# Order of small steps in two layers: node list before block table, attention exponential before weight copies, fewer clock keepers

## The chip, the core and the metric

The kernel runs on one core of a Trainium2 chip. TensorE (PE) multiplies, VectorE (DVE), ScalarE (ACT) and GpSimd (POOL) do the elementwise work, SyncE (SP) issues most DMAs. The metric is device time in microseconds for one execution of the whole program, lower is better. Each engine runs its own instructions in program order, and semaphores order the engines among each other.

## The reference

Eight layers over 625 nodes of 256 features and 10000 edges: four times a graph layer and a feed-forward layer, each `x = x + layer(layernorm(x))`. The two that the change touches are the third feed-forward layer, a mixture of 16 experts with two chosen for each node, and the last layer, attention over 64 slices in 8 heads:

```python
# third feed-forward layer
gate_logits = x @ gate_w + gate_b
topk_vals, topk_idx = top_k(gate_logits, 2)
topk_w = softmax(topk_vals)
h = relu(einsum('bsh,ehf->bsef', x, w1) + b1)          # 16 experts, 256 -> 512
expert_out = einsum('bsef,efh->bseh', h, w2) + b2      # 512 -> 256
y = x + sum(topk_w * expert_out[topk_idx])
return layer_norm(y)
# last layer
fx_mid, x_mid = heads(x @ W_fx + b_fx), heads(x @ W_x + b_x)
slice_weights = softmax((x_mid @ W_slice + b_slice) / temp)
slice_token = einsum('bhnc,bhng->bhgc', fx_mid, slice_weights) / (slice_norm + 1e-5)
q, k, v = slice_token @ W_q, slice_token @ W_k, slice_token @ W_v
attn = softmax(q k^T * D**-0.5)
out_x = einsum('bhgc,bhng->bhnc', attn @ v, slice_weights)
return out_x @ W_out + b_out
```

## The kernel before

Each layer is one block: the engines' streams of a layer are written one after the other as functions, and at the end of the block the engines meet. The 625 nodes lie as 5 tiles of 125. A layer opens with a normalisation: VectorE takes means and variances, GpSimd the reciprocal root, VectorE writes the normalised tiles `xn` (L196), TensorE turns them (`norm_tensor`, L212, ten transposes), ScalarE copies them to `xnT` (L218, L220). `keep_clock(nc, m, n)` (L991) issues n products of 128x512 whose result nobody reads. In float32 each such product shows as two matmul records. The third expert layer and the last layer open with three of them, ahead of the transposes, and the last layer has one more inside its attention (L2352).

**Third expert layer, `l2_ffn`.** TensorE makes the gate scores (L1353), VectorE picks two experts for each node and gives each (node, expert) a seat in blocks of 128 rows, where a block belongs to one expert. TensorE then makes the node list, which node sits in which seat (L1958, signal `who_made`), while VectorE makes the block table: which expert each block has and how many blocks are used (L1885 to L1898, signal `tables`). VectorE then turns the node list into integers (L1900, L1901, signal `who`) and makes the gate weights (L1903 to L1908). GpSimd waits for `nodes`, `who` and `tables`, loads the number of used blocks into a register (L1764) and gathers the rows of block 0 and block 1 (`fetch`, L1770); each later gather waits until TensorE has turned the block that used its buffer two before. The first eleven gathers need no register; those behind them stand under a condition on the number of blocks. SyncE waits for `tables`, reads a table word and issues the expert's weights, two transfers of 512 KB for each block, into two sets of buffers (L1750). TensorE turns block 0 (L1965), enters the loop over blocks and for each does the first layer (L1976, 16 records), turns the next block (L1965), and does the second layer (L1986, 8 records). ScalarE applies the bias and relu and stores the results (L1811, L1814); VectorE copies turned blocks and results out of PSUM (L1913, L1923). Then the results are gathered back (L1789) and added up. 17 blocks are used.

**Last layer, `l3_ffn`.** After the normalisation come logits, slice weights `sw`, tokens, q, k, v and the attention's raw values (L2341). From there TensorE turns the slice weights in four pairs of heads (L2348, five transposes a pair, the same two PSUM banks each time, so a pair waits until ScalarE has copied the one before, L2240), then the attention (L2355), makes its products with v (L2361, 16 records), with the output weights (L2366, 8 records, `pw`) and with the turned slice weights (L2372). ScalarE's order is: the four pairs of copies, the attention's exponential (L2242), the copies of the turned attention (L2244), of the v products (L2250), and of `pw` (L2253). VectorE prepares the exponential (L2287, L2288) and divides by its sum (L2290 to L2292).

Of the kernel before, what the change touches and what calls it, by code (L numbers as in the profile page):

```python
# [11 lines left out]
ALU = mybir.AluOpType  # L12
# [1645 lines left out]
def l2_ffn(nc, m, A, slices):  # L1658
# [4 lines left out]
    NE, NB = 16, 26  # L1663
    with ExitStack() as ctx:
        st = Stage(nc, ctx, "l2f")
        s, sb = st.sem, st.sb
# [89 lines left out]
        def _(pool):  # L1756
# [5 lines left out]
            pool.wait_ge(s("who"), 1)  # L1762
            pool.wait_ge(s("tables"), 1)
            blocks_used = pool.value_load(total_i[0:1, 0:1], min_val=1, max_val=NB)  # L1764
            SURE = 2 * N // P
# [14 lines left out]
            for b in range(SURE + 1):  # L1780
                fetch(b)
            fetch_from(SURE + 1)
            for h in range(2):
# [37 lines left out]
        def _(dve):  # L1821
# [59 lines left out]
            for j in range(2):  # L1881
# [4 lines left out]
                                             end[0:1, :].unsqueeze(1).to_broadcast([1, NB, NE]), ALU.is_ge))  # L1886
            steps.do(nc.vector.tensor_reduce(owner[:, :], after[:, :, :], AX.X, ALU.add))
            steps(nc.vector.tensor_scalar(info[:, :], owner[:, :], float(NE - 1), None, ALU.min))
            steps.do(nc.vector.tensor_scalar(owner[:, :], owner[:, :], NE - 0.5, None, ALU.is_lt))
# [8 lines left out]
            steps.do(nc.vector.tensor_copy(uses_i[:, :], uses[:, :]), s("tables"))  # L1898
            dve.wait_ge(s("who_made"), 1)
            steps.do(nc.vector.tensor_scalar(who[:, :], m.ps[:, 3, 0:NB + 1], -1.0, 0.0, ALU.add, ALU.max))  # L1900
            steps(nc.vector.tensor_copy(who_i[:, :], who[:, :]), s("who"))  # L1901
            dve.wait_ge(s("exp_out"), 1)
# [38 lines left out]
        def _(pe):  # L1941
            st.credit(pe, *[f"{n}{h}" for n in ("x_turned", "h_made0", "h_made1", "y_made") for h in range(2)])
            keep_clock(nc, m, 3)
            norm_tensor(nc, m, pe, st)
# [25 lines left out]
            def block_work(i, h, e):  # L1970
# [17 lines left out]
                ins.then_inc(s(f"y_made{h}"), 1)  # L1988

            for_blocks(pe, block_work)  # L1990
            pe.wait_ge(s("blocks_over"), 1)
# [196 lines left out]
def l3_ffn(nc, m, A, slices):  # L2188
    NH, D, G = 8, 64, 64
    SCALE = D ** -0.5  # L2190
    with ExitStack() as ctx:
# [29 lines left out]
        @block.scalar  # L2221
        def _(act):
            norm_scalar(nc, m, act, st)
            for t in range(NT):
                act.wait_ge(s("sw_in"), t + 1)
                nc.scalar.activation(sw[:, t, :, :], sw[:, t, :, :], ACT.Exp).then_inc(s("sw_exp"), 1)
            for c in range(KC):
                act.wait_ge(s("z_made"), c + 1)
                nc.scalar.activation(zT[:, c, :], m.ps[:, c, :], ACT.Copy).then_inc(s("zT"), 1)
            for j in range(2):  # L2230
                act.wait_ge(s("qk_made"), j + 1)
                nc.scalar.activation((qT, kT)[j][:, :], m.ps[0:D, 2 + j, :], ACT.Copy).then_inc(s("qk"), 1)
            act.wait_ge(s("v_made"), 1)
            nc.scalar.activation(v[:, :, :], m.ps[0:G, 4, :].rearrange("p (h d) -> p h d", h=NH), ACT.Copy).then_inc(s("v"), 1)

            for j in range(NH // 2):
                for n in range(2):
                    act.wait_ge(s("sw_turned"), 2 * j + n + 1)
                    a, b = ((0, 4 * TP), (4 * TP, N))[n]
                    nc.scalar.activation(swT[:, j, a:b], m.ps[:, 6 + n, 0:b - a], ACT.Copy).then_inc(s("swT"), 1)  # L2240
            act.wait_ge(s("at_in"), 1)
            nc.scalar.activation(at[:, :, :], at[:, :, :], ACT.Exp, scale=SCALE).then_inc(s("at_exp"), 1)  # L2242
            act.wait_ge(s("atT_made"), 1)
            nc.scalar.activation(atT[:, :, :], m.ps[0:G, 0, :].rearrange("p (h d) -> p h d", h=NH), ACT.Copy).then_inc(s("atT"), 1)  # L2244
            act.wait_ge(s("osT_made"), 1)
            act.wait_ge(s("osT_clear"), 1)
            for r in range(2):
                rows = slice(r * D, (r + 1) * D)
                heads = m.ps[rows, 1, :].rearrange("p (j r g) -> p j r g", r=2, g=G)
                nc.scalar.activation(osT[rows, :, rows], heads[:, :, r, :], ACT.Copy).then_inc(s("osT"), 1)  # L2250
            for j in range(NH // 2):
                act.wait_ge(s("pw_made"), j + 1)
                nc.scalar.activation(pw[:, j, :], m.ps[:, 2 + j, 0:C], ACT.Copy).then_inc(s("pw"), 1)  # L2253
# [45 lines left out]
        def _(pe):  # L2299
            keep_clock(nc, m, 3)  # L2300
            norm_tensor(nc, m, pe, st)
# [40 lines left out]
            ins.then_inc(s("att_made"), 1)  # L2342
            for j in range(NH // 2):
                for t in range(NT):
# [5 lines left out]
                    if t >= 3:  # L2350
                        ins.then_inc(s("sw_turned"), 1)
            keep_clock(nc, m, 1, bank=0)  # L2352
            pe.wait_ge(s("at"), 1)
# [5 lines left out]
            for h in range(NH):  # L2359
                pair = v[:, h // 2 * 2:h // 2 * 2 + 2, :].rearrange("p r d -> p (r d)")  # L2360
                ins = nc.tensor.matmul(m.ps[:, 1, h * G:(h + 1) * G], pair, atT[:, h, :], start=True, stop=True)  # L2361
            ins.then_inc(s("osT_made"), 1)
            pe.wait_ge(s("osT"), 2)
            pe.wait_ge(slices.sem("wout"), 16)
# [136 lines left out]
```

## Time and profile before

| | |
|---|---|
| three runs | 918.96, 932.89 and 917.11 us, median 918.96 |
| the profiled execution | 917.52 us |
| its span, first to last instruction | 915.7 us |
| busy in the span | PE 725.0 us, DVE 427.5, POOL 275.6, ACT 197.4 |
| mean granted clock of TensorE | 0.838 of full |

The span is what the profile's times are counted in; 1.8 us of the execution lie around it. Busy times are sums over the whole span and tell little about what a stretch waits for, so the rows further down are of single stretches. A row of the timeline is an instruction, or several alike merged: start, length, engine, line, what is written and read, and in brackets the idle time of the engine ahead of it and what ended that.

### The profile page before, as it was taken

How to read it: one execution, taken by the hardware profiler on the slowest of the kernel's cores; microseconds unless marked ns; L12 is line 12 of the kernel's file. 1: busy time of each engine (PE TensorE's matmuls, PEld its weight loads, DVE VectorE, ACT ScalarE, POOL GpSimd, SP SyncE). 2: the span in 40 equal slices, each digit the busy share in tenths (PEclk: the TensorE clock that was granted, in tenths of full speed). 3: DMA queues.
4: the chain of work that ended last, by engine and by line, in shares of the span. 5: the costliest groups of instructions: out<-in, count | busy, mean ns of one | idle time of the engine just before them, and what ended most of it. 6: DMA issues, size and time to landing. Idle time of an engine off the chain costs nothing. (4 is left out here: it accounts for less than half of the span.)

```text
span 915.7 us, 11725 instructions
## 1 busy us (share of the span) xinstructions
PE 725.0 (79%) x3152; PEld 499.2 (55%) x3153; DVE 427.5 (47%) x1192; ACT 197.4 (22%) x426; POOL 275.6 (30%) x247
## 2 busy tenths in 40 slices
PE   4889989898269377579869999785448997678977
PEld 2554434376248277557647777553347775443354
DVE  6867957562587745343332111614521115645410
ACT  4730000032122000056423444010012221101120
POOL 3888884000100288788240000101022216100000
PEclk8989999989569655579879999897569995798958
DMA  5979997099038233333121210100659972000001
GB/s 126 182 235 200 178 194 145 2 161 174 3 118 175 58 83 86 84 86 81 37 81 55 62 57 23 30 1 20 231 159 298 286 231 63 24 1 0 1 0 29
DMA packets 68705, 92.87 MB, mean 101 GB/s; under 512 B 23998, under 2 KB 53829, under 8 KB 67697
## 3 DMA queue, kind: packets, MB, share of 16 engines
q1 hardware_dynamic: 41710, 58.39, 26.4%
q0 software_dynamic: 22912, 26.42, 12.3%
q10 hardware_dynamic: 4026, 7.36, 2.4%
q8 instruction: 27, 0.44, 0.2%
q14 instruction: 30, 0.25, 0.1%
HBM read 83.71 MB, written 8.26 MB: 100 GB/s over the span
## 5 line engine op out<-in xcount | busy, mean ns | idle before, releaser
L1056 POOL DMA_INDIRECT l1g_G<-l_nodes,srci x80 | 101.7, 1271 | 30.4 <-issue 24.1
L564 PE MATMUL ps<-l0e_msg,l0e_oh 125*125 125x512 f32 x192 | 89.7, 614 | 3.0 <-DVE l0e_msg L494 2.5
L564 PEld LDWEIGHTS ps<-l0e_msg,l0e_oh 125*125 125x125 f32 x192 | 35.2, 192 | 48.0 <-issue 48.0
L1211 PE MATMUL ps<-l1g_wg,er_flat 125*125 125x257 f32 x192 | 49.7, 406 | 8.9 <-ACT l1g_wg L1075 6.1
L1342 DVE SCALAR_TENSOR_TENSOR l1f_acc<-ps,l1f_gate,l1f_acc 125x256 f32<-125x256 f32 x40 | 19.4, 484 | 73.6 <-PE ps L1314 73.6
L1331 ACT ACTIVATE l1f_h<-ps,l1f_coefs 128x313 f32<-128x313 f32 (+1 forms) x64 | 39.2, 613 | 57.8 <-PE ps L1318 57.8
L363 POOL DMA_INDIRECT mask_s<-l_nodes,srci x32 | 43.6, 1362 | 9.7 <-issue 9.7
L1211 PEld LDWEIGHTS ps<-l1g_wg,er_flat 125*125 125x125 f32 x192 | 36.1, 197 | 15.5 <-issue 10.0
L1770 POOL DMA_INDIRECT l2f_xb<-l_nodes,l2f_who_i x18 | 17.2, 955 | 87.5 <-PE ps L1965 59.8
L1976 PE MATMUL ps<-l2f_xT,l2f_w 128*128 128x128 f32 x272 | 35.8, 288 | 4.5 <-issue 2.8
L1199 PE MATMUL ps<-l1g_at,ident 80*125 80x125 f32 x160 | 34.8, 420 | 5.2 <-DVE l1g_tick L1144 4.7
L1976 PEld LDWEIGHTS ps<-l2f_xT,l2f_w 128*128 128x128 f32 x272 | 33.8, 200 | 8.8 <-issue 7.5
L1318 PE MATMUL ps<-xnT,l1f_w 128*128 128x312 f32 (+1 forms) x128 | 37.2, 452 | 1.0 <-ACT xnT L220 1.0
L1199 PEld LDWEIGHTS ps<-l1g_at,ident 80*125 80x125 f32 x160 | 33.9, 331 | 6.1 <-DVE l1g_tick L1144 5.3
L1811 ACT ACTIVATE l2f_hT<-ps,cols 128x128 f32<-128x128 f32 x68 | 19.7, 368 | 79.6 <-PE ps L1976 75.5
L363 POOL DMA_INDIRECT er_flat<-l_nodes,srci x24 | 31.5, 1314 | 14.2 <-issue 14.2
L1986 PE MATMUL ps<-l2f_w,l2f_hT 128*128 128x256 f32 x136 | 33.5, 390 | 2.3 <-ACT l2f_hT L1811 1.5
L1314 PE MATMUL ps<-l1f_w,l1f_h 128*125 128x256 f32 x160 | 35.2, 379 | 0.0
L1318 PE MATMUL ps<-l1f_h,l1f_w 128*128 128x312 f32 (+1 forms) x128 | 34.4, 427 | 0.0
L1075 ACT ACTIVATE l1g_wg<-l1g_G,l1g_w 125x256 f32<-125x256 f32 x80 | 33.8, 493 | 0.1
L1153 DVE TENSOR_TENSOR er_flat<-iota,dst 125x500 f32 x24 | 16.4, 682 | 36.8 <-PE ps L1001 30.5
L1532 POOL TENSOR_SCALAR l2g_dinv<-deg 125x5 f32<-125x5 f32 x1 | 0.2, 243 | 109.8 <-remote 109.8
(500 smaller groups left out, 1401.1 us busy)
## 6 DMA issues: line engine op xcount, KB each, us to landing
l2f_w<-in_l2f_w SPq DMA_DIRECT2D x34, 512.0 KB, 5.0
er_flat<-in_edge_attr SPq DMA_DIRECT2D x20, 480.0 KB
l1f_w<-in_l1f_w SPq DMA_DIRECT2D x24, 256.0 KB, 2.7
er_flat<-in_edge_attr SPq DMA_DIRECT2D x4, 1200.0 KB
er_flat<-end_rows SPq DMA_DIRECT2D x2, 2343.8 KB
l_results<-l2f_empty SPq DMA_DIRECT2D x1, 3328.0 KB, 14.1
mask_s<-end_rows SPq DMA_DIRECT2D x1, 2343.8 KB
l_results<-l2f_yb ACTq DMA_DIRECT2D x17, 128.0 KB, 4.7
```

The lines of the kernel that those rows point to most:

```text
L363: pool.indirect_dma_start(out=xg[b][:, u, :], out_offset=None, in_=table, in_offset=bass.IndirectOffsetOnAxis(ap=m.srci[:, 4 * q + u:4 * q ...
L564: nc.tensor.matmul(m.ps[0:TP, bass.ds(tile, 1), :].rearrange("p b c -> p (b c)"), oh[b][:, u, k * TP:(k + 1) * TP], msg[b][:, u, :, :].rea ...
L1056: pool.indirect_dma_start(out=G[:, e, :], out_offset=None, in_=table, in_offset=bass.IndirectOffsetOnAxis(ap=m.srci[:, e:e + 1], axis=0),) ...
L1075: ins = nc.scalar.activation(wg[h][:, u, 0:C], G[:, 4 * q + u, :], ACT.Copy, scale=w[:, 4 * q + u:4 * q + u + 1])
L1199: ins = nc.tensor.matmul(arow[c % 3][:, u // 4, u % 4 * TP:(u % 4 + 1) * TP], m.ident[0:ET, e:e + 1].to_broadcast([ET, TP]), at[:, :], sta ...
L1211: nc.tensor.matmul(m.ps[0:TP, bass.ds(tile, 1), 0:C + 1].rearrange("p b c -> p (b c)"), oh[:, h, u, k * TP:(k + 1) * TP], wg[h][:, u, :], ...
L1314: ins = nc.tensor.matmul(m.ps[0:TP, k % 8, 0:C], src[:, j, part * TP:(part + 1) * TP], w[:, j, :], start=j == 0, stop=j == kin - 1)
L1318: ins = nc.tensor.matmul(m.ps[:, k % 8, 0:b - a], w[:, j, c * P:(c + 1) * P], src[:, j, a:b], start=j == 0, stop=j == kin - 1)
L1331: nc.scalar.activation(hT[layer][e][:, c, a:b], m.ps[:, k % 8, 0:b - a], ACT.Relu, bias=bias, scale=scale)\
L1811: nc.scalar.activation(hT[h][:, c, :], m.ps[:, 2 + c // 2 * 2 + h, (c % 2) * P:(c % 2 + 1) * P], ACT.Relu, bias=m.col("L2_ffn_b1")[:, bass ...
L1976: ins = nc.tensor.matmul(m.ps[:, 2 + c // 2 * 2 + h, (c % 2) * P:(c % 2 + 1) * P], w1[h][:, (k * 4 + c) * P:(k * 4 + c + 1) * P], xT[h][:, ...
L1986: ins = nc.tensor.matmul(m.ps[:, 6 + h, 0:C], hT[h][:, c, :], w2[h][:, c * C:(c + 1) * C], start=c == 0, stop=c == 3)
```

## The change

In `l2_ffn`, GpSimd's wait for `tables` and its register load move from ahead of the first gather to behind the second. VectorE's wait for `who_made` and its two operations for the node list move from behind the block table to a place after its second step. TensorE gets a wait for `tables` between its first turn and the loop. The opening's clock keepers go from 3 to 1.

In `l3_ffn`, the opening's keepers go from 3 to 2 and the one inside the attention goes. ScalarE's exponential stands behind the first of four pairs of copies, and the fourth pair's turns on TensorE and its copies on ScalarE stand behind the products with v.

```diff
@@ l2_ffn, gpsimd
             pool.wait_ge(s("who"), 1)
-            pool.wait_ge(s("tables"), 1)
-            blocks_used = pool.value_load(total_i[0:1, 0:1], min_val=1, max_val=NB)
...
             for b in range(SURE + 1):
                 fetch(b)
+                if b == 1:
+                    pool.wait_ge(s("tables"), 1)
+                    blocks_used = pool.value_load(total_i[0:1, 0:1], min_val=1, max_val=NB)
@@ l2_ffn, vector
             steps.do(nc.vector.tensor_reduce(owner[:, :], after[:, :, :], AX.X, ALU.add))
+            dve.wait_ge(s("who_made"), 1)
+            steps.do(nc.vector.tensor_scalar(who[:, :], m.ps[:, 3, 0:NB + 1], -1.0, 0.0, ALU.add, ALU.max))
+            steps(nc.vector.tensor_copy(who_i[:, :], who[:, :]), s("who"))
             steps(nc.vector.tensor_scalar(info[:, :], owner[:, :], float(NE - 1), None, ALU.min))
...
             steps.do(nc.vector.tensor_copy(uses_i[:, :], uses[:, :]), s("tables"))
-            dve.wait_ge(s("who_made"), 1)
-            steps.do(nc.vector.tensor_scalar(who[:, :], m.ps[:, 3, 0:NB + 1], -1.0, 0.0, ALU.add, ALU.max))
-            steps(nc.vector.tensor_copy(who_i[:, :], who[:, :]), s("who"))
@@ l2_ffn, tensor
-            keep_clock(nc, m, 3)
+            keep_clock(nc, m, 1)
...
+            pe.wait_ge(s("tables"), 1)
             for_blocks(pe, block_work)
@@ l3_ffn, scalar
-            for j in range(NH // 2):
+            def weights_turned(j):
                 for n in range(2):
                     act.wait_ge(s("sw_turned"), 2 * j + n + 1)
                     a, b = ((0, 4 * TP), (4 * TP, N))[n]
                     nc.scalar.activation(swT[:, j, a:b], m.ps[:, 6 + n, 0:b - a], ACT.Copy).then_inc(s("swT"), 1)
+
+            weights_turned(0)
             act.wait_ge(s("at_in"), 1)
             nc.scalar.activation(at[:, :, :], at[:, :, :], ACT.Exp, scale=SCALE).then_inc(s("at_exp"), 1)
+            for j in range(1, 3):
+                weights_turned(j)
             act.wait_ge(s("atT_made"), 1)
...
                 nc.scalar.activation(osT[rows, :, rows], heads[:, :, r, :], ACT.Copy).then_inc(s("osT"), 1)
+            weights_turned(3)
@@ l3_ffn, tensor
-            keep_clock(nc, m, 3)
+            keep_clock(nc, m, 2)
...
-            for j in range(NH // 2):
+
+            def turn_weights(j):
...
-            keep_clock(nc, m, 1, bank=0)
+
+            for j in range(3):
+                turn_weights(j)
             pe.wait_ge(s("at"), 1)
...
             ins.then_inc(s("osT_made"), 1)
+            turn_weights(3)
             pe.wait_ge(s("osT"), 2)
```

## Rows read from the trace of the kernel before

**Rows 1.** Timeline, opening of the third expert layer.

```profile
638.54 5.36 PE L995 MATMUL ps<-iota,ident 128*128 128x512 f32 x6 [7.27 <-issue]
...
640.31 1.71 DVE L196 TENSOR_SCALAR xn<-x,mv,rstd 125x256 f32<-125x256 f32 x5 [1.64 <-POOL rstd L203]
...
644.78 1.07 ACT L218 ACTIVATE xnT<-ps 128x500 f32<-128x500 f32 x2 [17.34 <-PE ps L212]
```

**Rows 2.** Busy time by stretch: PE, PEld, DVE, ACT, POOL, granted clock, DMA share, GB/s.

```profile
646.10:647.10 1.00, 0.92 (x9) 0.93 (x9) 0.00 (x0) 0.02 (x1) 0.00 (x0) 0.99 1.08 375
658.00:662.00 4.00, 0.00 (x0) 0.00 (x0) 3.66 (x15) 0.00 (x0) 0.00 (x0) 0.50 0.00 0
700.00:710.00 10.00, 9.21 (x59) 7.89 (x57) 1.70 (x4) 2.29 (x8) 1.97 (x3) 1.00 0.96 301
886.00:887.00 1.00, 0.29 (x1) 0.00 (x0) 0.93 (x3) 0.00 (x0) 0.00 (x0) 1.00 0.00 0
```

**Rows 3.** Timeline, third expert layer from the tables into the loop.

```profile
663.04 0.44 PE L1958 MATMUL ps<-l2f_which,l2f_seat 125*128 125x27 f16 x10 [6.58 <-DVE l2f_which L1882]
663.51 0.57 DVE L1887 TENSOR_REDUCE l2f_owner<-l2f_after 1x26 f32<-1x416 f32 x1
...
665.44 0.16 DVE L1898 CAST l2f_uses_i<-l2f_uses 1x2 int32<-1x2 f32 x1
...
665.85 0.18 DVE L1901 CAST l2f_who_i<-l2f_who 128x27 int32<-128x27 f32 x1
...
667.10 36.53 SPq L1750 DMA_DIRECT2D l2f_w<-in_l2f_w  x15
...
667.68 1.12 POOL L1770 DMA_INDIRECT l2f_xb<-l_nodes,l2f_who_i  x1 [27.41 <-issue]
...
675.74 0.69 PE L1965 MATMUL ps<-ident,l2f_xb 128*128 128x128 f32 x2 [12.25 <-DMA l2f_xb<-l_nodes,l2f_who_i]
...
676.70 0.94 POOL L1770 DMA_INDIRECT l2f_xb<-l_nodes,l2f_who_i  x1 [6.64 <-PE ps L1965]
...
677.15 3.78 PE L1976 MATMUL ps<-l2f_xT,l2f_w 128*128 128x128 f32 x16 [0.72 <-DVE l2f_xT L1913]
...
682.91 1.95 PE L1976 MATMUL ps<-l2f_xT,l2f_w 128*128 128x128 f32 x16
```

**Rows 4.** From issue to landing: first four weight transfers (L1750), then third gather (L1770).

```profile
DMA to landing us min/median/max: 3.3/6.3/9.0
DMA to landing us min/median/max: 2.7/2.7/2.7
```

**Rows 5.** Timeline, last layer, the step that makes the exponential's input.

```profile
878.93 0.68 DVE L2288 TENSOR_TENSOR l3f_at<-ps,l3f_amx 64x512 f32<-64x512 f32 x1
```

**Rows 6.** Chain that ended last, in order of time: start, length, what (last layer).

```profile
884.56 0.75 ACT l3f_swT L2240 x2
885.31 0.52 ACT l3f_at L2242
...
887.53 0.65 PE ps L2355 x8
...
888.85 3.19 PE ps L2361 x16
...
892.90 3.64 PE ps L2366 x8
```

**Rows 7.** Groups by line and shape, last layer: weight loads of the turns.

```profile
L2348 PEld LDWEIGHTS ps<-ident,l3f_sw 125*128 125x128 f32 x20 | 3.7, 218 | 2.7 <-ACT l3f_swT L2240 2.6
```

**Rows 8.** Instructions of line 1789: shortest, median and longest in ns.

```profile
L1789 POOL DMA_INDIRECT l2f_yg<-l_results,l2f_slot_i x10: 1184/1204/3149, 758.9 to 774.6; - x10
```

**Rows 9.** Timeline, opening of the last layer.

```profile
827.39 4.80 PE L995 MATMUL ps<-iota,ident 128*128 128x512 f32 x6 [8.38 <-PEq L2108]
...
829.65 1.71 DVE L196 TENSOR_SCALAR xn<-x,mv,rstd 125x256 f32<-125x256 f32 x5 [1.82 <-POOL rstd L203]
...
833.08 1.07 ACT L218 ACTIVATE xnT<-ps 128x500 f32<-128x500 f32 x2 [13.65 <-PE ps L212]
```

## The prediction, made before the changed kernel was run

> **What bounds the kernel now.** The page of the profile shows TensorE as the busiest engine and its granted clock swinging between its two levels (1.2 and 2.4 GHz). The layers run one after the other with a barrier between, so I price each edit in its own stretch: time gained on the path of a stretch is gained by the kernel. After the page I read the chain of waits, then timelines of the stretches that the diff touches. In each the reader is to look for the thing that comes last.
>
> *Opening of the third expert layer* [rows 1]. The six records of the three clock keepers run from 638.54 to 643.90. The five normalised tiles begin at 640.31 and take 0.34 us each, so the last is ready at 642.02, but TensorE turns them only after the keepers. ScalarE gets them at 644.78, and the scores begin near 646.2 [rows 2].
>
> *From the tables to the first product* [rows 3]. VectorE finishes the block table (signal "tables") at 665.60 and the node list ("who") at 666.03. GpSimd waits for both, loads one word into a register and issues the first gather at 667.68. TensorE gets it at 675.74, 8.1 us later, and makes the first product at 677.15. The first weights, issued at 667.10, had landed after 3.3 us [rows 4], at 670.4: the gather is what comes last. It travels among four weight transfers of 512 KB. In the four microseconds from 658 the DMA engines moved nothing [rows 2], and the third gather, alone on the queues, landed in 2.7 us [rows 4]. Later in the loop TensorE is busy 9.2 of 10 us at full clock [rows 2] and each weight buffer is refilled when its last user is done. Nothing there waits for an absolute time: a loop that starts earlier ends earlier.
>
> *Last layer, attention* [rows 5, 6]. The exponential's input is ready at 879.61, but ScalarE first copies four pairs of turned weights. The pairs begin 1.77 us apart, from 879.24 to 884.56, and the exponential stands in the chain at 885.31. From there the work is serial through the 8 products that end at 896.54.
>
> **Opening: keepers 3 to 1.** Six records took 5.36 us, 0.89 each; two of them end at 640.3. From then the tiles pace TensorE. A turn at half clock takes about 0.22 us (20 weight loads of 218 ns [rows 7]), so eight turns from 640.7 end at 642.5 and ScalarE starts 2.2 us earlier. Against this, the scores had full clock for their first 0.92 us [rows 2], which at half would cost 0.8. Gain 1.4; bounds 0.5 (slower turns) and 2.8 (the clock does rise).
>
> **Tables: node list first.** All in times of before. The products behind the node list begin at 663.04 and take 0.44; VectorE reaches its new wait at 664.08, so that wait is free. The two operations then end at 664.52. They take 0.43 in all, by which "tables" moves to 666.03, and SyncE and ScalarE, which wait for it, move too: first weights issued at 667.5, landed at 670.8. VectorE's later work keeps its time, since the sum is the same.
>
> GpSimd's third gather begins 0.27 us after the turn that frees it (676.43 to 676.70), so I let the first begin 0.3 to 0.5 after the list, at 665.0, and land 2.7 later, at 667.7. TensorE turns it (0.69) and VectorE copies (0.43), done by 669.0. TensorE's new wait on "tables" is long over and its loop entry, with a table word to load, took at most the 0.7 us between the turns' end and the first product; both hide in the 1.8 us before the weights are there. First product 670.85 instead of 677.15: 6.3 us.
>
> The second gather leaves near 666.4. Behind it stand the moved wait and the register load: of the 1.65 us from 666.03 to 667.68, 1.3 beyond the usual delay. So the third gather goes near 668.9, where TensorE would allow it at 668.4. Nobody needs it until the second block is in work, some 4 us later: free. But it now travels in the weight burst. Of the first four weights the last landed 9.0 us after its issue at 669.2 [rows 4], with two gathers among them; only one is now. The second block wants the third weights 5.76 us after the first product (682.91 less 677.15), at 676.6, where the last landed at 678.2, or 678.6 with the shift. So a stall lies between 0 and 2.0; I take 0.3, since the third weights are ahead of the last and one gather less is among them. Gain 6.0. Upper bound 6.3. Lower: the first gather still needs 8.1 us from 665.0, gain 2.7.
>
> A rule speaks against this part. First the row: of ten gathers of results one held GpSimd 3.15 us where 1.20 is usual [rows 8]. Held up so by 1.95, the first gather lands at 669.7, the copy ends at 671.0 and the first product loses 0.2 us. The Trainium skill, page "SBUF — State Buffer", section "Who interferes with whom", says that GpSimd can't write the descriptors of its DMAs while a VectorE operation holds the port pair that they share. The moved gathers fall among VectorE's short table operations, so by it they lose at most a few tenths each, and the sum stays within 0.2 of what it is.
>
> **Last layer, opening: keepers 3 to 2** [rows 9]. Six records took 4.80; four at 0.80 to 0.89 end near 830.8 instead of 832.19. The last tile is ready at 831.36. Eight turns from 830.9, paced by tiles, end near 832.1 against 833.08 now. Gain 1.0, upper bound 1.4. Lower: the turns run at half clock too (eight at 0.22 from 831.2, gain 0.1) and so do 1.6 us of the logits behind them, the time of the two keeper records that go, which costs 0.8: net -0.7.
>
> **Last layer, attention.** Exponential from 879.9 to 880.5 (a pair's 0.75 plus 0.52 from 879.24 [rows 6]); the turns of the next pair last until 881.0, so it is hidden. VectorE's three steps took from 885.83 to 887.48, 1.65: now 882.2. Pairs 1 and 2 keep their times: turns until 882.95, copies until 883.54. TensorE turns the attention from 882.97 at half clock, 0.95 instead of 0.65. ScalarE's copy ends at 884.6, the 16 products (3.19 with the first half microsecond at full clock, 3.4 at half) at 888.0, ScalarE's two copies (0.8) at 888.8. TensorE meanwhile turns pair 3, 888.0 to 889.3. That is 0.5 us past the copies: so much of the hidden work comes back. The 8 products, 3.64 before and 3.8 wholly at half, end at 893.1 instead of 896.54. Gain 3.4. The keeper that goes ended at 886.3, before its successor at 887.53 was ready to start, so its own time was covered; it may have bought the full clock seen from 886 [rows 2], whose loss is in the figures (0.3, 0.2 and 0.2). Lower bound 2.2, if the output products behind them lose full clock for 2.4 us, two thirds of what the 8 products had at half (my choice); upper 4.5, if full clock comes 2.2 us earlier.
>
> **Sum.** 1.4 + 6.0 + 1.0 + 3.4 = 11.8 us. The profiled execution took 917.52 (span 915.7 and 1.8 around it), so 905.7. The three runs shown have a median of 918.96 and a lowest of 917.11; I give 906. All lower bounds: 0.5 + 2.7 - 0.7 + 2.2 = 4.7, so 912.8. All upper: 2.8 + 6.3 + 1.4 + 4.5 = 15.0, so 902.5.
>
> **Rivals.**
> *The gather stays late* (0.18). Held until the weight burst begins, it shares the engines with it and lands after 8 us as now; this part gains 0 to 2.7, the kernel takes 909.0 to 911.7. For it: the 3.15 us row. Against: 1.8 us of slack before the weights.
> *The clock comes later* (0.10). Fewer keepers and, in the last layer, the lower bounds of both parts: 2.9 lost of 4.4, and 0.9 in the expert layer: 906 + 3.8 is 910. For it: full clock at 886 came right after a keeper. Against: four keeper records remain in the last opening, with dense products behind them.
> *More comes* (0.07). Where moved work meets full clock, the 8 products lose up to 1.8 us, and so does the first block's first layer (3.78 against 1.95 [rows 3]). On the upper sum that gives 899 to 901.
> *Slower than before* (0.03). The expert loop, started in pieces by waits for weights, stays at half clock. A block pays 1.8 in its first layer and about as much in its second, whose 8 products have the shape of the 8 above: 3.6 us. From 3.3 blocks on the 11.8 are gone; all 17 would give 967. Against: full clock now comes within 5.8 us of the first product and stays [rows 2, 3].
> The forecast itself has 0.62.
>
> **Numbers.** About 2% (18.4 us) is what a measurement of this kernel can tell from no change. Under 900.6: 0.07. Over 937.3, nine blocks at half: 0.02. Within: 0.91. The range 901 to 913 holds the forecast, both middle rivals and the bounds of the sum.
>
> **What would show it.** The first gather landing in 3 us, ahead of the weights; the first product about 5 us after "tables" (now 11.6) and waiting for weights; the exponential right behind the first pair of copies; TensorE turning pair 3 between the 16 and the 8 products; the 8 products ending 13.5 us after the exponential's input (now 16.9). The forecast would be wrong with a gather 8 us under way, half clock in the loop, or a stall above 2 us before the second block.

## The result, and the profile after

Eleven runs of the changed kernel have a median of 916.66 us (907.27 to 923.94); eleven of the kernel before 922.97 us (917.11 to 932.89). The ratio is 0.9921, with a 95% interval of 0.9891 to 0.9950: of 922.97 us that is a gain of 7.3 us (4.6 to 10.1), less than the 2% that would be called faster. The ratio leaves out one run of each kernel, 923.94 and 932.89, which the chip executed in a slower state, so it is not the quotient of the two medians. 906 was forecast, with a range of 901 to 913: the measured median lies 3.7 us above the range and 10.7 above the value. The profiled execution took 916.89 us, where the one before took 917.52. So by the two profiles almost nothing was gained, and the first task is to see why.

Timeline of the changed kernel, third expert layer, in the order of [rows 1] and [rows 3]; the columns are those of the rows before.

```profile
646.39 2.05 PE L995 MATMUL ps<-iota,ident 128*128 128x512 f32 x2 [7.27 <-issue]
...
648.16 1.70 DVE L196 TENSOR_SCALAR xn<-x,mv,rstd 125x256 f32<-125x256 f32 x5 [1.64 <-POOL rstd L203]
...
650.26 1.07 ACT L218 ACTIVATE xnT<-ps 128x500 f32<-128x500 f32 x2 [17.28 <-PE ps L212]
...
651.65 3.02 PE L1353 MATMUL ps<-l2f_wr,xnT 128*125 128x16 f32 x20 [1.21 <-ACT xnT L220]
...
669.25 0.18 DVE L1891 CAST l2f_who_i<-l2f_who 128x27 int32<-128x27 f32 x1
...
670.25 1.12 POOL L1768 DMA_INDIRECT l2f_xb<-l_nodes,l2f_who_i  x1 [22.12 <-DVE l2f_who_i L1891]
...
670.65 0.16 DVE L1902 CAST l2f_uses_i<-l2f_uses 1x2 int32<-1x2 f32 x1
...
671.68 0.95 POOL L1768 DMA_INDIRECT l2f_xb<-l_nodes,l2f_who_i  x1 [0.31 <-issue]
...
672.32 25.00 SPq L1750 DMA_DIRECT2D l2f_w<-in_l2f_w  x11
...
674.05 0.69 PE L1966 MATMUL ps<-ident,l2f_xb 128*128 128x128 f32 x2 [5.66 <-DMA l2f_xb<-l_nodes,l2f_who_i]
...
675.01 0.94 POOL L1768 DMA_INDIRECT l2f_xb<-l_nodes,l2f_who_i  x1 [2.39 <-PE ps L1966]
...
679.11 3.78 PE L1977 MATMUL ps<-l2f_xT,l2f_w 128*128 128x128 f32 x16 [4.37 <-DMA l2f_w<-in_l2f_w]
...
685.22 1.95 PE L1977 MATMUL ps<-l2f_xT,l2f_w 128*128 128x128 f32 x16
```

Three things are to be seen. First, the keepers start at 646.39, where before they started at 638.54. No instruction ahead of them differs, so 7.85 us of the comparison of the two profiles belong to neither kernel. In fourteen profiles of this study that start lies between 638.54 and 654.74, and the profile of before had the earliest of all. Second, the order of the list and the tables is as described: the first gather goes out before the tables end, and TensorE gets its rows 3.8 us later (8.1 before). Third, the first product then waits 4.37 us more, for its *weights*: 8.3 us from the end of the tables (670.81) to 679.11, where before there were 11.55. About 5 were forecast.

From issue to landing in the changed kernel, first weights and then the second gather; the first weights of before took 3.3 [rows 4].

```profile
DMA to landing us min/median/max: 6.7/6.7/6.7
DMA to landing us min/median/max: 6.4/6.4/6.4
```

What the core's DMA engines moved, in GB/s for each quarter of a microsecond: the kernel before from 666 to 676 us, then the changed one from 670 to 680.

```profile
GB/s 0 0 0 0 0 0 0 0 82 180 213 360 377 377 426 393 442 360 360 360 197 33 49 66 82 66 66 164 328 246 213 213 229 311 377 246 377 410 377 229
```

```profile
GB/s 0 0 0 0 0 0 0 0 98 98 115 82 66 164 33 49 49 82 66 33 164 180 82 197 197 262 279 328 344 344 459 393 426 459 360 459 393 426 459 377
```

Before, the weights (issued at 667.10) flowed at 360 to 440 GB/s from 668.75 on; a hole of 33 to 82 GB/s came at 671.25, some 0.8 us after the first weights were in (670.4). In the changed kernel the hole stands ahead: from the weights' issue at 672.32 until 676.25 less than 200 GB/s flow, mostly 33 to 115. And the engines aren't idle in it. Busy time by stretch, columns as in [rows 2], three stretches of the changed kernel and then the hole of before:

```profile
671.00:673.00 2.00, 0.00 (x0) 0.00 (x0) 1.10 (x6) 0.00 (x0) 1.32 (x2) 0.50 0.25 49
673.00:676.00 3.00, 0.69 (x2) 0.29 (x2) 0.42 (x1) 0.00 (x0) 0.94 (x1) 0.50 0.75 97
676.00:681.00 5.00, 1.89 (x9) 1.89 (x10) 0.00 (x0) 0.00 (x0) 0.00 (x0) 0.50 0.94 369
```

```profile
671.25:672.75 1.50, 0.00 (x0) 0.00 (x0) 0.00 (x0) 0.00 (x0) 0.00 (x0) 0.50 0.21 60
```

At a busy share of 0.75 they move 97 GB/s, at 0.94 they move 369. The hole of before is another thing: the engines are busy only 0.21 of it. What keeps them busy in the changed kernel's hole is seen by queue, from 673 to 676 us (packets, MB, share of the 16 engines' time; `software_dynamic` is the queue of GpSimd's gathers, `hardware_dynamic` that of the weights):

```profile
q0 software_dynamic: 50, 0.14, 54.8%
q1 hardware_dynamic: 36, 0.15, 20.0%
```

The gathers' packets hold the engines for over half of the hole, the weights' for a fifth.

The last layer: its opening (as [rows 9]), then the chain of the attention (as [rows 6]).

```profile
829.64 3.75 PE L995 MATMUL ps<-iota,ident 128*128 128x512 f32 x4 [8.38 <-PEq L2110]
...
834.67 1.07 ACT L218 ACTIVATE xnT<-ps 128x500 f32<-128x500 f32 x2 [12.99 <-PE ps L212]
...
882.00 0.68 DVE L2295 TENSOR_TENSOR l3f_at<-ps,l3f_amx 64x512 f32<-64x512 f32 x1
882.30 0.76 ACT L2242 ACTIVATE l3f_swT<-ps 128x500 f32<-128x500 f32 x2 [2.14 <-PE ps L2356]
...
882.94 0.62 ACT L2246 ACTIVATE l3f_at<-l3f_at 64x512 f32<-64x512 f32 x1
```

```profile
884.72 1.30 PE ps L2356 x5
886.02 1.00 PE ps L2365 x8
...
887.69 3.67 PE ps L2371 x16
891.36 1.24 PE ps L2356 x5
892.60 3.24 PE ps L2377 x8
```

The exponential stands right behind the first pair, the last pair's turns (L2356) between the 16 and the 8 products, and the 8 products end at 895.84, 13.2 us after the exponential's input (882.68); 16.9 before.

To leave out what lies upstream, I count from the keepers of the expert layer to the span's end: 277.16 us before, 268.61 after. The change is worth 8.55 us between these two profiles, against 11.8 forecast. All in us; "scores on VectorE" is its first step on the gate scores, and "token products" are TensorE's products that make the tokens, up to the first product for q:

| stretch | before | after | gained | forecast |
|---|---|---|---|---|
| keepers to scores on VectorE | 11.25 | 8.32 | 2.93 | 1.4 |
| scores to end of tables | 15.81 | 16.10 | -0.29 | in the next |
| end of tables to first product | 11.55 | 8.30 | 3.25 | 6.0 |
| first product to last layer's keepers | 150.24 | 150.53 | -0.29 | in the one above |
| keepers to first logits, last layer | 7.08 | 6.43 | 0.65 | 1.0 |
| token products | 6.39 | 7.86 | -1.47 | 0 |
| exponential's input to output products | 17.39 | 13.62 | 3.77 | 3.4 |

The stretches left out of the table agree within 0.01 us.

### The profile page after: what moved, and what is told of

It is laid out like the page before. It is cut to its first block and busy times, and to the rows that moved or that the text cites. A ratio compares the mean times of both kernels' runs of the same rounds, so it can differ in the third digit from the quotient of the medians.

```text
span 915.0 us, 11710 instructions
## 1 busy us (share of the span) xinstructions
PE 728.6 (80%) x3144; PEld 502.1 (55%) x3145; DVE 428.1 (47%) x1192; ACT 197.3 (22%) x426; POOL 275.1 (30%) x247
## 5 line engine op out<-in xcount | busy, mean ns | idle before, releaser
L564 PE MATMUL ps<-l0e_msg,l0e_oh 125*125 125x512 f32 x192 | 93.0, 633 | 3.4 <-DVE l0e_msg L494 2.7
L363 POOL DMA_INDIRECT count<-l_nodes,srci x24 | 30.9, 1286 | 7.3 <-issue 7.3
```

The lines of the kernel that those rows point to most:

```text
L363: pool.indirect_dma_start(out=xg[b][:, u, :], out_offset=None, in_=table, in_offset=bass.IndirectOffsetOnAxis(ap=m.srci[:, 4 * q + u:4 * q ...
L564: nc.tensor.matmul(m.ps[0:TP, bass.ds(tile, 1), :].rearrange("p b c -> p (b c)"), oh[b][:, u, k * TP:(k + 1) * TP], msg[b][:, u, :, :].rea ...
```

## The experiments

**The parts alone.** Which part has the gain, and do the parts disturb one another? Three kernels start from the one before and take one part each: `list_only` the moves around the node list and the tables, `attn_only` the last layer's attention with its keeper, `keepers_only` the fewer keepers of the two openings.

```diff
@@ list_only, vector
+            dve.wait_ge(s("who_made"), 1)
...
@@ list_only, gpsimd
-            pool.wait_ge(s("tables"), 1)
...
+                if b == 1:
+                    pool.wait_ge(s("tables"), 1)
...
@@ list_only, tensor
+            pe.wait_ge(s("tables"), 1)
@@ keepers_only, l2_ffn
-            keep_clock(nc, m, 3)
+            keep_clock(nc, m, 1)
@@ keepers_only, l3_ffn
-            keep_clock(nc, m, 3)
+            keep_clock(nc, m, 2)
```

> The kernel before with the node-list part alone: list made ahead of the table, gathers ahead of GpSimd's wait for the tables. All keepers and the last layer as before. Theory A (gather and weights in each other's way): the second gather is still under way when the first weights are issued, as in the changed kernel, so the first weights land 6 to 7.5 us after issue instead of 3.3, and the first product stands 8.3 us after the table's end (before 11.55; changed 8.30). Gain of the stretch about 3 us, kernel time about 3 us (0.3%) less. Theory B (the slow weights of the changed kernel were chance or came from its earlier place behind the clearing of the results): first weights land in 3.3 to 4 us, first product 4.8 to 5.5 us after the table's end, gain 6 us.

> The kernel before with the attention part alone (exponential behind the first pair of copies, fourth pair behind the products with v, no keeper inside); openings with three keepers each. From the exponential's input to the start of the output products: before 17.4 us, changed kernel 13.6. If that gain is the order's alone: 13.4 to 13.9 here, kernel time 3.5 to 3.8 us less. If a part of it was the clock's doing in that one execution, it differs from 13.6 by more than 0.5 with the granted clock.

> The kernel before with only the opening keepers cut, 3 to 1 in the third expert layer and 3 to 2 in the last. From the start of the keepers to the first score operation of VectorE: before 11.25 us, changed 8.32; if full clock comes on the heels of the one keeper again 8.3, if it stays at half until the scores are done 9.5 to 10. Last layer, from the start of the keepers to the first logits: before 7.1, changed 6.4, here 6.4 to 7.0. Sum of both 2 to 3.6 us off the kernel's time. Rival: cutting them costs the full clock later in a dense stretch, then the first block of the expert loop or the first tile of logits takes twice its time (3.8 us more at most each).

Measured: 0.9987 (0.9950 to 1.0025), 0.9973 (0.9934 to 1.0012) and 1.0005 (0.9969 to 1.0040). No interval excludes 1: effects of 2 to 3 us are smaller than what ten runs resolve here, so the traces have to speak. From the expert layer's keepers to the end they give 274.10, 273.67 and 275.06 us against 277.16, that is 3.06, 3.49 and 2.10 gained. Their sum is 8.65 and all together gave 8.55, but that they agree so closely is in part chance. The 8.55 hold a loss of 1.47 in the token products, where the three parts gained 0.07, 0.11 and 0.48; and `keepers_only` lost 1.06 in its last stretch (18.45 instead of 17.39) and 0.71 in the loop, which no keeper of it touches, so 2.10 is a lower figure for the keepers. (Its profiled execution took 931.62 us, 14 more than before's; it reached the keepers only at 654.74, 16 us later.) Stretch by stretch the parts give what the whole gave: 3.4 from the tables to the first product in `list_only` (3.25 in the whole), 3.6 in `attn_only` (3.8), 2.9 and 0.7 in the two openings of `keepers_only` (2.9 and 0.65). In `list_only` the first weights land after 6.5 us, so the moved list alone makes the hole.

**Two gathers in flight.** Theory A: with the list first, both gathers are under way when the weights start, and this holds the weights up. Rival B: the weights are late for another reason (the wake-up from an idle queue, or VectorE's work beside them), and a delayed gather changes nothing. `hold_second` lets the second gather wait for the first weights.

```diff
             for b in range(SURE + 1):
+                if b == 1:
+                    pool.wait_ge(s("w00"), 16)
                 fetch(b)
```

> The changed kernel with one wait more: GpSimd issues the second gather only when the first expert weights have landed. Theory A (second gather and first weights in each other's way): the first weights land 3.3 to 4.0 us after issue instead of 6.7, the first product stands 4.9 to 5.5 us after the table's end instead of 8.30. The second gather then lands 3 to 6 us later, and TensorE wants it 3.8 us after the first product: at most 2 us of the 3.3 won are lost there. Kernel time 1 to 3.4 us below the changed kernel's. Theory B (weights slow for another reason): first weights still 6 us or more, and the kernel 2 to 4 us slower than the changed one by the late gather.

Its timeline, from the first weights to the second turn:

```profile
666.59 25.39 SPq L1750 DMA_DIRECT2D l2f_w<-in_l2f_w  x11
...
670.35 3.77 PE L1979 MATMUL ps<-l2f_xT,l2f_w 128*128 128x128 f32 x16 [1.34 <-DMA l2f_w<-in_l2f_w]
...
670.49 0.95 POOL L1768 DMA_INDIRECT l2f_xb<-l_nodes,l2f_who_i  x1 [4.85 <-DMA l2f_w<-in_l2f_w]
...
676.03 0.69 PE L1968 MATMUL ps<-ident,l2f_xb 128*128 128x128 f32 x2 [1.90 <-DMA l2f_xb<-l_nodes,l2f_who_i]
```

The weights land after 3.6 us and the first product comes 5.27 us after the tables instead of 8.30: A holds, and the 3.0 us that were missing are there. But the kernel isn't faster than the changed one: 0.9934 (0.9899 to 0.9969) against 0.9921. The held gather now travels behind four weight transfers, TensorE gets it 5.5 us after its issue and waits 1.90 for it, and the second block starts 9.57 us after the first instead of 6.11. What the first product gained, the second block gave back; from the end of the tables to the gathering of results it is 90.37 us against 90.27 (89.40 to 90.27 in the four profiles that have the changed kernel's code there).

**Making room for the held gather.** `split_burst` adds a wait on SyncE to `hold_second`: the fourth weights stay behind the second gather.

```diff
+                    if l == 1 and h == 1:
+                        sp.wait_ge(s("xb1"), 16)
```

> The changed kernel with the second gather held until the first weights have landed, and the fourth weight transfer held until that gather has landed. With the second gather held alone, the first product came 5.27 us after the table's end, but the gather took 5.5 us behind four weight transfers and the loop lost 3.1 to 3.3 us of it again. Theory A (the gather lost to the length of the queue ahead of it): with three transfers ahead, it lands about 1.4 us earlier or more (512 KB at the 380 KB per us that the burst moves), so TensorE does not wait for it by more than 0.5 us; first product at 5.3, loop from the first product to the gathers of results 82 to 83 us instead of 85.1; kernel 2 to 3 us below the changed one. Rival: the gather takes 5.5 us however short the queue, or the fourth weights are late: loop at 84.5 us or more, nothing won.

```profile
677.33 0.44 PE L1970 MATMUL ps<-ident,l2f_xb 128*128 128x128 f32 x2 [1.39 <-DMA l2f_xb<-l_nodes,l2f_who_i]
...
685.98 3.13 PE L1981 MATMUL ps<-l2f_xT,l2f_w 128*128 128x128 f32 x16 [2.38 <-DMA l2f_w<-in_l2f_w]
```

0.9967 (0.9922 to 1.0012). Neither the 2 to 3 us under the changed kernel nor a wait below 0.5 us came. The wait for the gather shrank only from 1.90 to 1.39, and a new one came: 2.38 us for the third block's weights. SyncE issues in order, so behind the held fourth transfer stood the fifth. From the tables to the gathering of results: 91.84, the longest of all variants of the changed kernel.

**The weights behind the gathers.** The other way round: the first weights wait until both gathers have landed (`weights_last`), or only the first (`weights_after_first`, with `xb0` in the same line).

```diff
+                    if l == 0 and h == 0:
+                        sp.wait_ge(s("xb1"), 16)
```

> The changed kernel with SyncE issuing the first weights only when the second gather has landed. Theory A (second gather and first weights in each other's way): alone, the second gather lands 3.8 us after issue instead of 6.4, the first weights 3.3 to 3.7 us after theirs instead of 6.7. First product 8.3 to 9.0 us after the table's end, about as in the changed kernel (8.30) though the weights leave 3 us later: the collision costs what avoiding it by order costs. Theory B (the first weights are slow by themselves when issued this soon, whatever the gather does): they still take 6 us or more, first product at 11 us or later.

> The changed kernel with SyncE issuing the first weights only when the first gather has landed; the second gather, issued 1.4 us after the first, is then still about 1.3 us from landing. Theory A1 (it takes two gathers in flight when the weights start; one is harmless, as the third gather, 0.7 us ahead of the weights, was in the run with the weights behind the second gather, where they took 4.0 us): first weights land 3.6 to 4.3 us after issue, first product 7.2 to 8.0 us after the table's end (changed 8.30), table's end to the gathers of results 89 us instead of 90.3. Theory A2 (any gather just ahead of the weights makes the hole): they land after 6 us or more, first product at 9.7 us or later, kernel 1 to 2 us slower than the changed one.

The issue of the first weights and the first product, `weights_last` and then `weights_after_first`:

```profile
671.60 10.83 SPq L1752 DMA_DIRECT2D l2f_w<-in_l2f_w  x6
...
675.75 3.78 PE L1979 MATMUL ps<-l2f_xT,l2f_w 128*128 128x128 f32 x16 [5.15 <-DMA l2f_w<-in_l2f_w]
```

```profile
674.38 7.79 SPq L1752 DMA_DIRECT2D l2f_w<-in_l2f_w  x5
...
677.76 3.78 PE L1979 MATMUL ps<-l2f_xT,l2f_w 128*128 128x128 f32 x16 [2.92 <-DMA l2f_w<-in_l2f_w]
```

In `weights_after_first` the second gather is still under way when the weights start, and they land after 3.2 us. In `weights_last` they land after 4.0, with the third gather issued 0.72 us ahead. So one gather in flight costs up to 0.7 us, and two cost over 3. Weights issued *later* than in the changed kernel are there *earlier*: the first product comes 6.84 us after the tables, not 8.30. `weights_last` pays 9.05 for the wait itself, but keeps all three gathers at 3.7 to 3.8 us, and from the tables to the gathering of results it has 89.94, `weights_after_first` 89.02 (changed kernel: 89.40 to 90.27). So only the second lies below the changed kernel's own spread. One execution of `weights_last` took 913.05 us. `weights_after_first` was timed at 911.62 against 926.14, 0.9822 (0.9752 to 0.9893), on four and seven runs only.

**Both at once.** `two_first` joins what held: the second gather waits for the first weights, and the third and fourth weights wait until that gather has landed.

```diff
+                    if l == 0 and h == 1:
+                        sp.wait_ge(s("xb1"), 16)
...
+                if b == 1:
+                    pool.wait_ge(s("w00"), 16)
                 fetch(b)
```

> The changed kernel with the second gather held until the first weights have landed and the third and fourth weight transfers held until that gather has landed. First product 5.3 us after the table's end as in the other two with a held gather. If the second gather's 5.5 and 4.7 us there came from the weights queued ahead of it, it lands in 3.8 to 4.5 us here and TensorE's turn of the second block waits less than 0.7 us. The second block then waits for the third weights, issued about 9 us after the table's end: it starts at 12.5 to 13.5 (changed kernel 14.4), the third block at 17 to 18.5 (changed 19.0), and the sum from the table's end to the gathers of results is 88.5 to 90 us. Rival: the loop's start is bound by the two megabytes of the first four weights plus three gathers however they are ordered; then the third block again starts at 19 to 20 and the sum is 90 to 91, as in the five orders run so far.

> The same kernel as in the single look before it (second gather held until the first weights have landed, third and fourth weights until that gather has landed), now timed over rounds on the same chip as the changed kernel. In the look the stretch from the table's end to the gathers of results was 87.9 us where the changed kernel has 90.3. If that is systematic, the same stretch gives 87.4 to 88.6 here, and the ratio to the kernel before is 0.002 to 0.003 below the changed kernel's.

> The changed kernel as it is, timed again beside it. Stretch from the table's end to the gathers of results 89.7 to 90.5 us with the first weights landing 6.4 to 7 us after issue again, ratio to the kernel before 0.990 to 0.993. If the slow first weights were chance in the one profile of it, they land in 4 us or less here and the stretch is below 88.5 us.

```profile
671.85 11.02 SPq L1752 DMA_DIRECT2D l2f_w<-in_l2f_w  x6
...
675.71 3.78 PE L1981 MATMUL ps<-l2f_xT,l2f_w 128*128 128x128 f32 x16 [1.45 <-DMA l2f_w<-in_l2f_w]
...
679.28 0.66 PE L1970 MATMUL ps<-ident,l2f_xb 128*128 128x128 f32 x2
...
682.75 1.49 PE L1981 MATMUL ps<-l2f_xT,l2f_w 128*128 128x128 f32 x11 [0.76 <-DMA l2f_w<-in_l2f_w]
```

The first product comes 5.37 us after the tables, TensorE no longer waits for the held gather (the turn has no wait beside it), and 0.76 us for weights is all that is left ahead of the second block (1.14 in its second profile). From the tables to the gathering of results it takes 87.87 and 88.64 us in two profiles, the least of all. Timed side by side, `two_first` has 912.02 us and 0.9866 (0.9813 to 0.9920) in six runs, the changed kernel 916.17 and 0.9924 (0.9891 to 0.9956) in twelve, both against 923.9. The ratios differ by 0.006, where 0.002 to 0.003 was expected. Both intervals exclude 1; that `two_first` beats the changed kernel is likely by the traces, but the two intervals overlap.

**The attention.** `pair_stays` undoes the fourth pair's move and keeps the exponential early; `keeper_back` puts the one keeper back ahead of the attention's turns.

```diff
@@ pair_stays, scalar
-            for j in range(1, 3):
+            for j in range(1, 4):
                 weights_turned(j)
...
-            weights_turned(3)
@@ pair_stays, tensor
-            for j in range(3):
+            for j in range(4):
                 turn_weights(j)
...
-            turn_weights(3)
@@ keeper_back, tensor
+            keep_clock(nc, m, 1, bank=0)
             pe.wait_ge(s("at"), 1)
```

> The changed kernel with the fourth pair of turned weights back ahead of the attention on both engines; the exponential stays behind the first pair. From the exponential's input to the output products: before 17.4 us, changed 13.6. The order of TensorE then gives the attention's turn 1.77 us later (one pair), and 1.3 of pair 3's turns are no longer between the 16 and the 8 products, of which 0.2 us were past ScalarE's copies: 15.2 us. Rival: the exponential's place alone made the gain, then 13.6 to 14.0.

> The changed kernel with the one clock keeper put back inside the attention, behind the third pair's turns. It is two records of 0.85 us at half clock, and the attention to turn is now ready before TensorE is free, so it lies on the path: 13.6 us from the exponential's input to the output products become 15.2 to 15.4. Rival: it brings full clock for the 16 and the 8 products behind it (3.67 and 3.43 us, half of each to win): then 12 to 13.6.

From the exponential's input to the output products `pair_stays` took 15.58 us against 17.39 before and 13.62 after: half of the attention's gain (1.8) is the exponential's place, the other half (2.0) the moved pair. The nine profiles with the changed order have 13.60 to 13.82, `pair_stays` is one profile. `keeper_back` took 14.62. Its keeper, then its 8 products with the output weights, and the same products in the changed kernel:

```profile
889.37 1.92 PE L995 MATMUL ps<-iota,ident 128*128 128x512 f32 x2
...
897.66 2.72 PE L2378 MATMUL ps<-l3w_wout,l3f_osT 128*128 128x256 f32 x8
```

```profile
892.39 3.43 PE L2377 MATMUL ps<-l3w_wout,l3f_osT 128*128 128x256 f32 x8
```

With the exponential early the attention's turns are no longer late, and the keeper stands on the path: 1.7 us. It gives back 0.7 in the 8 products, which reach full clock (2.4 GHz) in their course: granted 0.50 from 897.66 to 898.66, 0.81 from there to 900.40. The 16 products ahead of them stay at 3.67 us. Net it costs 1.0, so taking it out was part of the gain. One execution of each took 921.21 and 921.4 us, which can't show effects of this size.

## Why the prediction was right and wrong

**The base.** The sum was taken from 917.52, the profiled execution's own time. Its own trace shows it to be a quick one: 638.54 us to the third expert layer, the least of fourteen profiles of identical code. Against the median of eleven runs, 922.97, the base was 5.45 us low, about half of the 10.7 by which the value missed. The three runs shown went from 917 to 933; the range had no term for that. This alone decides that the measured median lies outside: on 922.97 the same sum gives 911.2 and the same range reaches 918, while the traced gain of 8.55 on the old base would still give 909.0 where 916.66 was measured.

**Tables: node list first** was forecast at 6.0 and gave 2.7: 3.25, less 0.29 for tables that end later (foreseen at 0.43), less 0.29 in the loop (0.3 foreseen). This is the step of the mechanism that failed, and in it one term: "first weights issued at 667.5, landed at 670.8". The 3.3 us from issue to landing were taken over from a burst that began when the first gather was just being written; with two gathers ahead of it the same transfer took 6.7. The prediction weighed what the weights do to the gathers and not what the gathers do to the weights, and took the second gather's earlier issue for harmless. `hold_second` put the 3.0 us back at the first product, which shows it. The gain still came out at the stated lower bound of 2.7, but by luck: that bound stood for a late gather. The rest of the step held: VectorE's wait was free, the register load and TensorE's table word were hidden, the first gather left 0.8 us after the list (0.3 to 0.5 said) and landed in 3.8 us (2.7 said), both off the path. The stall before the second block was put at 0.3; it starts 6.11 us behind the first instead of 5.76.

**The rule on the shared port.** The Trainium skill, page "SBUF — State Buffer", section "Who interferes with whom", was weighed at a few tenths. The gathers beside VectorE's short table operations kept GpSimd 1.12 and 0.95 us; the same two forms took 1.12 and 0.94 in [rows 3], the first of them with VectorE idle beside it. So none were lost in their lengths; whether the 0.8 us from the list to the first gather hold some, no run separates. The long gather of results came again, one of ten:

```profile
L1790 POOL DMA_INDIRECT l2f_yg<-l_results,l2f_slot_i x10: 1180/1204/3137, 761.1 to 776.7; - x10
```

**Opening of the expert layer**: 1.4 forecast, 2.9 measured, outside its bounds by 0.1. Full clock came in the middle of the turns.

```profile
648.70:649.70 1.00, 1.00 (x5) 0.97 (x6) 1.00 (x4) 0.00 (x0) 0.00 (x0) 0.50 0.88 177
649.70:650.70 1.00, 0.74 (x7) 0.50 (x5) 0.16 (x1) 0.44 (x1) 0.00 (x0) 0.98 0.93 213
```

So the scores' products (L1353) took 3.02 us. In five of the ten other profiles with this opening the clock stayed low and they took 4.38; there the stretch is 10.02 instead of 8.32, a gain of 1.2, which is what the forecast of 1.4 had in mind. The step has two outcomes; the prediction gave one as its number and the other only as its upper bound (2.8).

**Opening of the last layer**: 1.0 forecast, 0.65 measured (0.3 to 0.9 in the other profiles that have this change).

**Attention**: 3.4 forecast, 3.8 measured, the 8 products 13.2 us after the input (13.5 said), and pair three where it was said to be. The second largest term held, step by step, with two small misses that cancel. The 16 products were wholly at half clock (granted 0.50, 1.2 GHz) and took 3.67 us, where 3.4 were allowed; the 8 products took 3.43 (granted 0.55), where 3.8 were said.

**Token products.** Nothing was forecast for them and they took 1.47 us more. The granted clock was 0.99 from 868.0 to 868.2 and 0.50 from there to 869.0, with TensorE busy throughout: the groups of four took 0.45 us ahead of the fall and 0.68 behind. In the kernel before it fell as well, at 868.8, but there only the last of the eight groups was left, where here it was five. Whether the change has a part in it stays open. The three kernels whose last layer opens with three keepers have 6.3 to 6.4 us there; of the eleven profiles with two keepers, three have 5.9 and eight 7.6 to 7.9. No run set out to tell that apart.

**The rivals.** "The gather stays late" gave 909.0 to 911.7 and its gain of 0 to 2.7 for this part comes close to the 2.7 seen, but by a mechanism that wasn't there: the gather was early. "The clock comes later" did come in the expert layer's opening in five of eleven profiles, but these still gained 1.2 there; in the last layer it came at most in the token products; "more comes" and "slower than before" didn't come either, the stretch of the loop is within 0.3 us of before. None of the four held the weights' delay. By the sum of the trace (8.55) instead of 11.8, and from 922.97 instead of 917.52, the value would have been 914.4. The 2.2 us that are left to 916.66 lie within what the interval allows (the gain is 4.6 to 10.1).

## What to carry to other kernels

When a small transfer is issued earlier, ask what it is now ahead of, and not only what it leaves behind: a duration from issue to landing holds for the queues as they stood, and is no property of the transfer. Take the base of a forecast from the median of the runs, and cross-check the profiled execution where two profiles share code: here unchanged stretches behind the first change agreed within 2 us, mostly within 0.1, while the code ahead of it spread over 16. And when a stall is removed, look at who is queued behind the new wait on the same engine; here that decided between a variant that gave everything back and one that kept it.

## What the runs showed of the hardware

Two GpSimd gathers of 128 rows in flight, when a burst of 512 KB transfers starts from SyncE, held up its first transfer: it landed after 6.5 to 6.7 us in all five profiles of that order, and after 3.2 to 4.0 in the nine others. In that hole the DMA engines show a busy share of 0.75 at 97 GB/s, 0.55 for the gathers' packets and 0.20 for the weights'; with one gather in flight the first weights lose at most 0.7 us. The hole of the profile before, behind its first weights, is of another kind, as its busy share is 0.21. The share of the gathers' queue rose from 11.8% to 16.3% of the engines' time, for the same 144 packets, in stretches of 16 us that hold the start of the burst:

```profile
q0 software_dynamic: 144, 0.39, 11.8%
```

```profile
q0 software_dynamic: 144, 0.39, 16.3%
```

The Trainium skill, page "DMA: Bandwidth & Descriptors", section "Queues, rings and completion order", says that each engine takes turns between the queues it has work for, packet by packet. The trace is in line with it: from 673 to 676 us the gathers moved 50 packets and the weights 36. By the shares of the 16 engines' 48 us, a gather's packet took 0.53 us there and one of the weights 0.27 (estimates), so each turn given to the gathers holds the weights up for longer. Why the packets get longer, and why two gathers cost several times what one does, no run here shows: that stays open.

A second thing: a single keeper at a layer's opening has two outcomes in the same code, 8.32 or 10.02 us (six and five of the eleven profiles that have it), where three keepers gave 11.25 in all three. Fewer keepers gained in this stretch in both.
